# Scatters of a look-up table dealt out over GpSimd's waits, and a normalisation moved beside gathers, in a graph network on one core

## The chip, the cores and the metric

One core of a Trainium2 chip runs the whole program. The time is the device time of one execution in microseconds; the kernel before took 8495.75 us (median of three runs, 8495.09 to 8535.6). The engines are TensorE (PE), VectorE (DVE), ScalarE (ACT), GpSimd (POOL) and SyncE (SP). In this kernel GpSimd issues all indirect DMAs (gathers and scatters by an index), SyncE the plain ones.

## The reference

Four layers of a graph network over N = 50000 nodes of 64 values and E = 25000 edges (source, destination, attributes); each layer is x + layer(relu(normalise(x))). For the change the second and third matter:

```python
# layer 1, over pairs of nodes
i1 = tanh(i1 @ ii_W1 + ii_b1) @ ii_W2 + ii_b2
out = segment_sum(i1, idx_j, num_segments=N)
# layer 2: ten steps of propagation over the edges
deg = segment_sum(w, row); dinv = rsqrt(max(deg, 1e-12))
h = segment_sum((dinv[row] * w * dinv[col])[:, None] * h[col], row)
```

A node that is no edge's source keeps its row in the propagation; only sources have changing rows. The kernel holds these in slots (one for each edge, sorted by source), and a step of the propagation gathers for each edge the row of its other node, from a table that holds the N node rows and behind them the slots.

## The kernel before, in words

The program is a chain of stages. Each is a block in which every engine has its own instruction list; all start it together and meet at its end. An edge has a slot in an array of 128 partitions by T = 196 columns. An indirect DMA serves one column (128 rows), so a pass over all edges is 196 indirect DMAs of GpSimd.

In order: five sort steps (`sort_step`, lines 247 to 368) rank the edges by source and by destination and scatter their records; `build_order` (line 399) by source; layer 0 with three stages, `att_rows` (gathers of x rows in 14 chunks, computation by the other engines), `att_weights` (a maximum over all edges by a GpSimd all-reduce at line 855, then angles) and `att_sums`; `build_order` by destination; `k.recycle`, a block in which GpSimd resets its DMAs and clears the semaphores; layer 1 with `pair_weights` (loads and a few small products) and `pair_rows`, in which GpSimd alternates gathers with sends of finished rows (`gather_and_send`, line 1472; a send waits for the rows that VectorE made, line 1429); `k.recycle`; `locate`; `k.recycle`; `build_sums`; then `start_propagation`, `propagate`, and two more layers.

`locate` (line 1849) finds for each source the slot in which its row will be and writes it into place_of, a DRAM array of N integers that was filled with each node's own number in the last sort step (`own_rows`, line 1532). VectorE computes `last_row` (the node, or a number out of bounds) and `rows` (the slot) in a short chain, then GpSimd scatters them (line 1882) and waits for all. Beside it `NormNodes` (line 1566) normalises all N rows of x2 in 16 blocks of up to 128 x 26 x 64: SyncE loads a block, VectorE centres it, ScalarE squares it (line 533), VectorE sums, ScalarE takes the root (line 538), VectorE scales it (line 517), SyncE stores it into two tables.

`build_sums` (line 1972) gathers from place_of the place of each edge's other node (line 2000). Beside it VectorE and TensorE build matrices `sums` and degrees (line 2055), ScalarE takes a root and then multiplies 196 slices of `sums` by a scale (line 2041):

```python
for t in range(T):
    act.activation(sums[:, t, :], sums[:, t, :], ACT.Copy, scale=scale[:, t:t + 1]).then_inc(scaled, 1)
```

The columns of the records by source (`load_columns`, line 1844) are loaded by SyncE during `pair_rows`.

Of the kernel before, what the change touches and what calls it, by code (L numbers as in the profile page):

```python
# [7 lines left out]
P = 128  # L8
# [11 lines left out]
T = 196  # L20
# [378 lines left out]
def build_order(k, o, records):  # L399
# [3 lines left out]
    with ExitStack() as st:  # L403
# [10 lines left out]
        block = st.enter_context(nc.Block())  # L414

# [213 lines left out]
def layer0(k, a, o, x1):  # L629

    nc = k.nc
    with ExitStack() as layer:
# [4 lines left out]
        att_rows(k, a, o, xs, v, hs)  # L637
        att = k.sb("att", [P, T], F32, layer)
        att_weights(k, a, o, hs, att)
# [3 lines left out]
def att_rows(k, a, o, xs, v, hs):  # L643
# [4 lines left out]
    with ExitStack() as st:  # L648
# [33 lines left out]
        @block.gpsimd  # L682
        def _(pool):
            pool.engine_nop().then_inc(k.opened, 1)
            gather_rows(pool, k, a["x"], N - 1, [o.key, o.other], gb, idx, staged, landed, freed, 1)
# [124 lines left out]
def att_weights(k, a, o, hs, att):  # L810
# [5 lines left out]
    with ExitStack() as st:  # L816
# [168 lines left out]
def pair_weights(k, a, w):  # L985
# [8 lines left out]
    with ExitStack() as st:  # L994
# [17 lines left out]
        for q in range(2):  # L1012
# [7 lines left out]
                  (bs[:, 0:1], col(g("pi_b1"))), (bs[:, 1:2], col(g("pi_b2")))]  # L1020

# [66 lines left out]
def layer1(k, a, o, x1, x2, load_early):  # L1088

    nc = k.nc  # L1090
    with ExitStack() as st:
# [4 lines left out]
        pair_weights(k, a, w)  # L1096
        sender = Sender(k, st, o, scan)
        pair_rows(k, o, w, x1, x2, xs, scan, sender, load_early)


def pair_rows(k, o, w, x1, x2, xs, scan, sender, load_early):
# [3 lines left out]
    with ExitStack() as st:  # L1105
# [12 lines left out]
        rows_copied, cols_landed = k.sem("rows_copied", st), k.sem("cols_landed", st)  # L1118
# [14 lines left out]
        def _(pool):  # L1133
            pool.engine_nop().then_inc(k.opened, 1)
            gather_and_send(pool, k, x1, [o.other, o.key], gb, idx, staged, landed, freed, 1, sender, x2,
                            ready=(rows_copied, 16))

        @block.sync
        def _(sp):
# [4 lines left out]
            load_early(sp, cols_landed)  # L1144
            sp.wait_ge(cols_landed, 16)
# [326 lines left out]
def gather_and_send(pool, k, gather, idxs, stages, idx_stage, staged, landed, freed, per_turn, sender, table, ready=None):  # L1472
# [28 lines left out]
    if ready is not None:  # L1501

        pool.wait_ge(*ready)
# [5 lines left out]
    with pool.Fori(3, NIT) as i:  # L1509
# [22 lines left out]
def own_rows(k, st, block, place_of):  # L1532

    k.phase("own")
    Q = 125
    own = k.sb("own", [Q, N // Q], I32, st)
    copied, made = k.sem("copied", st), k.sem("made", st)

    @block.gpsimd
    def _(pool):  # L1540
        pool.iota(own[:, :], [[1, N // Q]], base=0, channel_multiplier=N // Q).then_inc(made, 1)

# [1545 lines left out]
```

## Time and profile before

| | |
|---|---|
| median of the runs | 8495.75 us |
| profiled execution | 8486.01 us, span 8484.2 us |
| GpSimd | busy 5814.1 us (69%) |
| TensorE | 3925.8 us (46%), weight loads 2848.9 us (34%) |
| VectorE | 3765.8 us (44%) |
| ScalarE | 1106.7 us (13%) |
| indirect DMAs' queue | 219936 packets, 10.4% of 16 engines |
| plain DMAs' queue | 336098 packets, 18.5% of 16 engines |

Busy shares are averages over all stages. A row of the timeline has start, duration, engine, line, operation, what is written and read, and in brackets how long the engine was idle before it and what ended that. Issuing an indirect DMA keeps GpSimd busy for about a microsecond; when its data lands is another matter.

### The profile page before, as it was taken

To read this page: it belongs to the slowest core of one execution; us is meant where nothing else is said; L and a number is where in the kernel's file an instruction comes from. 1 tells how busy PE (TensorE), PEld (TensorE's weight loads), DVE (VectorE), ACT (ScalarE), POOL (GpSimd) and SP (SyncE) were. 2 spreads that over 40 slices of the span, in tenths; PEclk is the share of its full clock that TensorE was granted. 3 is DMA by queue.
4 is the path that set the end of the run, shared out by engine and by line. 5 is a ranking of instruction groups with operands and counts; after the bars stand their busy time and mean duration, and the time that the engine had idled before them with its cause. 6 is when DMAs were issued, how large, how long until landed. Compare 5 with 4: busy or idle time off the path is not lost. (4 is left out here: it accounts for less than half of the span.)

```text
span 8484.2 us, 63921 instructions
## 1 busy us (share of the span) xinstructions
PE 3925.8 (46%) x17494; PEld 2848.9 (34%) x17494; DVE 3765.8 (44%) x7614; ACT 1106.7 (13%) x1936; POOL 5814.1 (69%) x5715
## 2 busy tenths in 40 slices
PE   5643201320066771400455565555655584981891
PEld 3221101220022330400444554445544464551560
DVE  7554203668456666403222222222222333881791
ACT  0000001220022222020111111111111121210210
POOL 1776776757577756777676776776767466787786
PEclk9576655665555655655555555555555567995995
DMA  0002001100121004103444444444444524224524
GB/s 8 6 14 73 6 6 28 25 17 14 58 49 22 21 15 142 44 17 104 127 145 144 134 137 142 146 144 133 133 144 144 180 75 122 53 17 91 136 17 74
DMA packets 556216, 658.82 MB, mean 78 GB/s; under 512 B 356361, under 2 KB 404851, under 8 KB 552254
## 3 DMA queue, kind: packets, MB, share of 16 engines
q1 hardware_dynamic: 336098, 507.44, 18.5%
q0 software_dynamic: 219936, 149.29, 10.4%
q8 instruction: 73, 1.20, 0.1%
q14 instruction: 109, 0.89, 0.0%
HBM read 376.68 MB, written 322.53 MB: 82 GB/s over the span
## 5 line engine op out<-in xcount | busy, mean ns | idle before, releaser
L2286 POOL DMA_INDIRECT prop_steps_rows<-table,cols_place x1960 | 1898.3, 969 | 784.4 <-issue 617.9
L2386 PE MATMUL prop_steps_ps<-prop_steps_rows,slots_sums 128*128 128x64 f32 x3920 | 874.6, 423 | 1584.3 <-DMA prop_steps_rows<-table,cols_place 1117.8
L2386 PEld LDWEIGHTS prop_steps_ps<-prop_steps_rows,slots_sums 128*128 128x128 f32 x3920 | 847.4, 331 | 1622.8 <-issue 945.2
L2471 DVE SCALAR_TENSOR_TENSOR prop_steps_ps<-prop_steps_old,cols_keep,prop_steps_ps 128x64 f32<-128x64 f32 x1960 | 391.1, 282 | 1599.9 <-PE prop_steps_ps L2386 1599.3
L2763 POOL DMA_INDIRECT base<-conv_rows_rows_all,spline_to x392 | 635.8, 1622 | 133.9 <-issue 124.9
L1488 POOL DMA_INDIRECT pair_rows_rows<-x,pair_rows_idx x392 | 430.8, 1099 | 126.5 <-issue 115.2
L191 POOL DMA_INDIRECT rec_src<-sort_rec_stage,sort_rec_idx x392 | 384.2, 980 | 136.6 <-issue 114.7
L191 POOL DMA_INDIRECT rec_dst<-sort_rec_stage,sort_rec_idx x392 | 384.0, 980 | 136.5 <-issue 114.7
L225 POOL DMA_INDIRECT att_rows_rows<-in_x_dram,att_rows_idx x392 | 374.8, 956 | 132.0 <-issue 120.8
L2829 PE MATMUL conv_rows_ps_m<-conv_rows_w,conv_rows_zt 128*128 128x320 f32 x1568 | 458.5, 436 | 3.0 <-DVE conv_rows_prod L2976 2.9
L2419 ACT ACTIVATE prop_steps_new<-prop_steps_ps 128x896 f32<-128x896 f32 (+3 forms) x160 | 131.8, 824 | 2103.8 <-DVE prop_steps_ps L2471 2103.6
L368 PE MATMUL sort_ps_x<-sort_hot,all_identb 128*128 x1568 | 314.0, 309 | 128.8 <-DVE sort_prod L330 127.4
L330 DVE SCALAR_TENSOR_TENSOR sort_prod<-sort_hot,sort_ps_x 128x256 f32<-128x256 f32 x784 | 308.0, 419 | 137.4 <-PE sort_ps_x L368 127.0
L1709 PEld LDWEIGHTS prop_steps_ps_o<-prop_steps_w,prop_steps_hidden 128*128 128x128 f32 x1600 | 324.0, 309 | 59.5 <-issue 59.5
L1709 PE MATMUL prop_steps_ps_o<-prop_steps_w,prop_steps_hidden 128*128 128x64 f32 x1600 | 340.6, 401 | 6.1 <-DVE prop_steps_both L1792 6.1
L2543 POOL DMA_INDIRECT xh<-slot_pass_both,cols_to x198 | 198.1, 1000 | 177.5 <-DVE slot_pass_both L517 120.2
L2829 PEld LDWEIGHTS conv_rows_ps_m<-conv_rows_w,conv_rows_zt 128*128 128x128 f32 x1568 | 284.5, 191 | 100.2 <-issue 8.0
L1234 PE MATMUL pair_rows_ps_i<-pairs_basis,pair_rows_ut 64*128 64x512 f32 x392 | 308.4, 928 | 3.0 <-DVE pair_rows_prod L1301 3.0
L191 POOL DMA_INDIRECT x<-att_sums_stage,att_sums_idx x196 | 251.1, 1281 | 82.9 <-issue 57.3
L1458 POOL DMA_INDIRECT x<-pair_weights_stage,pair_weights_send_idx x196 | 195.8, 999 | 148.3 <-DVE pair_weights_stage L1429 80.1
L2752 POOL DMA_INDIRECT conv_rows_rows_all<-xh,spline_odd_row x196 | 210.6, 1075 | 86.2 <-issue 59.4
L2752 POOL DMA_INDIRECT conv_rows_rows_all<-base,by_dst_other x196 | 208.4, 1063 | 70.8 <-issue 59.4
(504 smaller groups left out, 8270.8 us busy)
## 6 DMA issues: line engine op xcount, KB each, us to landing
prop_steps_old<-table SPq DMA_DIRECT2D x140, 448.0 KB
prop_steps_tot<-total SPq DMA_DIRECT2D x140, 448.0 KB
total<-prop_steps_tot SPq DMA_DIRECT2D x140, 448.0 KB, 3.1
table<-prop_steps_new SPq DMA_DIRECT2D x130, 448.0 KB, 2.8
prop_steps_rows<-table,cols_place POOLq DMA_INDIRECT x1960, 3.9
xh<-prop_steps_both SPq DMA_DIRECT2D x20, 1250.0 KB
table<-slots_yt SPq DMA_DIRECT2D x30, 832.0 KB, 6.6
base<-conv_rows_yt SPq DMA_DIRECT2D x130, 192.0 KB, 4.2
```

What stands on the lines that cost most here:

```text
L191: pool.indirect_dma_start(table, bass.IndirectOffsetOnAxis(ap=idx_stage[s][:, t:t + 1], axis=0), stages[s][:, t, :], None, bounds_check=li ...
L225: pool.indirect_dma_start(stages[s][:, t, g, :], None, table, bass.IndirectOffsetOnAxis(ap=idx_stage[s][:, g, t:t + 1], axis=0), bounds_ch ...
L368: last = pe.matmul(ps_x[h][:, 0:DIG], k.identb[:, :], hot[:, bass.ds(i * 14 + (j + q), 1), :].rearrange("p o d -> p (o d)"), start=False, ...
L1234: pe.matmul(ps_i[j][:, :], ut[:, ring, j * P:(j + 1) * P], w.basis[:, :], start=True, stop=True).then_inc(i_made, 1)
L1488: pool.indirect_dma_start(stages[s][:, t, g, :], None, gather, bass.IndirectOffsetOnAxis(ap=idx_stage[s][:, g, t:t + 1], axis=0), bounds_c ...
L1709: last = pe.matmul(self.ps_o[:, q * D:(q + 1) * D], self.hidden[:, ring, h, q % 2, q // 2 * P:(q // 2 + 1) * P], self.w1[:, h, :], start=h ...
L2286: pool.indirect_dma_start(gb[s][:, t, :], None, tables[q], bass.IndirectOffsetOnAxis(ap=pr.place[:, at:at + 1], axis=0), bounds_check=None ...
L2386: last = pe.matmul(sums_of(c, t, t + 1), sums[:, c * CH + t, :], gb[s][:, t, :], start=True, stop=True)
L2471: last = dve.scalar_tensor_tensor(out=cell, in0=old[s][:, t, :], scalar=pr.keep[:, c * CH + t:c * CH + t + 1], in1=cell, op0=ALU.mult, op1 ...
L2752: pool.indirect_dma_start(rows_all[:, t, :], None, rows, bass.IndirectOffsetOnAxis(ap=row_of[:, t:t + 1], axis=0), bounds_check=None, oob_ ...
L2763: pool.indirect_dma_start(base, bass.IndirectOffsetOnAxis(ap=spline.to[:, t:t + 1], axis=0), rows_all[:, t, :], None, bounds_check=None, o ...
L2829: pe.matmul(to[e], zt[:, ring, (2 * e + q) * P:(2 * e + q + 1) * P], w[:, q, :], start=q == 0, stop=False)
```

## The change

place_of's 196 scatters leave `locate` and are issued in eight portions by a new class `Places`: 20 in `build_order` by source and 24 in that by destination (there GpSimd had nothing to do), each followed by a wait until all scatters under the semaphore have landed (`finish`); 44 behind the gathers of `att_rows`; 16 behind the all-reduce of `att_weights`; 22 in `pair_weights`; and 25, 25 and the remaining 20 ahead of the last three sends of `pair_rows`, with a `finish` at its end. The rest of `locate` goes beside the last sort step's scatters, with the load of the columns; its three iotas and that of `own_rows` go into the first sort step. `locate` and one `k.recycle` are gone as stages. `NormNodes` goes into `build_sums`: SyncE loads and stores there, VectorE clears two buffers first and normalises behind its own chain, and ScalarE puts 12 or 13 of its 196 scalings ahead of each block's square and root.

```diff
+class Places:
+    def send(self, pool, k, count, limit=None):
+        limit, set_limit = bound_register(pool, k, N - 1) if limit is None else limit
+        set_limit()
+        for t in range(self.next, min(self.next + count, T)):
+            pool.indirect_dma_start(self.place_of, bass.IndirectOffsetOnAxis(ap=self.pr.last_row[:, t:t + 1], axis=0),
+                                    self.pr.rows[:, t:t + 1], None, bounds_check=limit, oob_is_err=False
+                                    ).then_inc(self.sent, 16)
+        self.next = min(self.next + count, T)
+    def finish(self, pool):
+        pool.wait_ge(self.sent, 16 * (self.next - self.begun))
...
 def build_order(k, o, records, places, count):
+        @block.gpsimd
+        def _(pool):
+            places.send(pool, k, count)
+            places.finish(pool)
...
 def att_rows(k, a, o, xs, v, hs, places):
+            gather_rows(pool, k, a["x"], N - 1, [o.key, o.other], gb, idx, staged, landed, freed, 1, limits=limits)
+            places.send(pool, k, 44, limits)
...
 def att_weights(k, a, o, hs, att, places):
             pool.partition_all_reduce(ends_all[:, :], ends[:, :], P, RMAX).then_inc(all_made, 1)
+            pool.wait_ge(all_made, 1)
+            places.send(pool, k, 16)
...
 def pair_weights(k, a, w, places):
+            places.send(pool, k, 22)
...
 def gather_and_send(pool, k, gather, idxs, stages, idx_stage, staged, landed, freed, per_turn, sender, table, ready, places):
+    places.send(pool, k, 25, (limit, set_limit))
     send(NCH - 3, NIT - 2, 1)
+    places.send(pool, k, 25, (limit, set_limit))
     send(NCH - 2, NIT - 1, 0)
+    places.send(pool, k, T, (limit, set_limit))
     send(NCH - 1, NIT - 1, 1)
     sender.send_end(pool, limit, table)
+    places.finish(pool)
...
 def build_sums(k, pr, sums, place_of, x2, ys):
+            nodes.sync(sp, x2, ys)
...
-            for t in range(T):
-                act.activation(sums[:, t, :], sums[:, t, :], ACT.Copy, scale=scale[:, t:t + 1]).then_inc(scaled, 1)
+            for c in range(nodes.BLOCKS):
+                for t in range(c * T // nodes.BLOCKS, (c + 1) * T // nodes.BLOCKS):
+                    act.activation(sums[:, t, :], sums[:, t, :], ACT.Copy, scale=scale[:, t:t + 1]).then_inc(scaled, 1)
+                nodes.scalar(act, c)
...
             ch = Chain(dve, chain)
+            nodes.clear(dve)
...
+            nodes.vector(dve, len(ys))
...
-            sort_step(k, None, (rec[d], place[d], k.rec_dram[d][1]), beside=lambda st, block: own_rows(k, st, block, place_of))
+            sort_step(k, None, (rec[d], place[d], k.rec_dram[d][1]), beside=beside_last)
-        locate(k, pr, place_of, x2, [tables[0][0:N, :], tables[1][0:N, :]])
-        k.recycle()
```

## Rows read from the trace of the kernel before

**Rows 1.** Groups by line, 3240 to 3516 us: shapes, count | busy, mean ns | idle.

```profile
L1882 POOL DMA_INDIRECT place_of<-slots_rows,slots_last_row x196 | 191.0, 974 | 67.0 <-issue 63.4 <-DVE slots_rows L1935 3.6
L533 ACT ACT_TABLE_LOAD x16 | 20.5, 1283 | 40.9 <-PEq L80 39.9
```

**Rows 2.** Timeline, GpSimd, end of the second sort step and start of the third.

```profile
463.07 0.98 POOL L191 DMA_INDIRECT rec_src<-sort_rec_stage,sort_rec_idx  x1 [0.30 <-issue]
...
472.70 0.20 POOL L181 COPY sort_rec_idx<-all_place_dst 128x14 int32<-128x14 int32 x1 [8.65 <-ACTq L245]
```

**Rows 3.** Timeline, VectorE, the order by source and the stage behind it.

```profile
1313.46 0.22 DVE L434 MEMSET order_keyx<- 128x198 f32 x1 [386.09 <-PEq L245]
...
1330.38 0.22 DVE L750 MEMSET att_rows_wbd<- 128x192 f32 x1 [0.61 <-POOLq L684]
```

**Rows 4.** Timeline, end of the attention rows, attention weights, start of the sums.

```profile
1840.99 0.95 POOL L225 DMA_INDIRECT att_rows_rows<-in_x_dram,att_rows_idx  x1 [0.30 <-issue]
...
1894.85 0.26 DVE L830 TENSOR_SCALAR att_weights_valid<-all_slot 128x196 f32<-128x196 int32 x1 [0.31 <-PEq L648]
...
1900.57 0.37 POOL L855 PARTITION_ALL_REDUCE att_weights_ends_all<-att_weights_ends  x1 [58.62 <-issue]
...
1904.52 6.80 DVE L573 CAST att_sums_one_mask<-by_src_mask 128x12740 uint8<-128x12740 bf16 x1 [0.89 <-PEq L816]
```

**Rows 5.** Timeline, VectorE, order by destination, pair weights, start of the pair rows.

```profile
2261.37 0.22 DVE L434 MEMSET order_keyx<- 128x198 f32 x1 [36.87 <-PEq L873]
...
2277.48 0.29 DVE L465 COPY by_dst_whole<-order_ps 65x128 f32<-65x128 f32 x1 [0.78 <-PE order_ps L429]
2287.67 0.17 DVE L1057 MEMSET pairs_first<- 128x128 f32 x1 [9.90 <-PEq L80]
...
2308.56 6.69 DVE L573 CAST pairs_sum_mask<-by_dst_mask 128x12544 uint8<-128x12544 bf16 x1 [0.52 <-PEq L994]
```

**Rows 6.** Timeline, GpSimd, the last three sends of the pair rows.

```profile
3088.68 0.22 POOL L1453 COPY pair_weights_send_idx<-by_dst_last_in 128x14 int32<-128x14 int32 x1
3110.17 1.69 POOL L1458 DMA_INDIRECT x<-pair_weights_stage,pair_weights_send_idx  x1 [21.28 <-DVE pair_weights_stage L1429]
...
3174.15 1.71 POOL L1458 DMA_INDIRECT x<-pair_weights_stage,pair_weights_send_idx  x1 [43.09 <-DVE pair_weights_stage L1429]
...
3208.45 1.70 POOL L1458 DMA_INDIRECT x<-pair_weights_stage,pair_weights_send_idx  x1 [15.74 <-DVE pair_weights_stage L1429]
```

**Rows 7.** Timeline, `locate`, `build_sums` and the start of the next stage.

```profile
3241.74 0.22 DVE L1912 MEMSET slots_after<- 128x196 f32 x1 [29.54 <-PEq L80]
...
3260.36 1.45 DVE L1563 MEMSET slots_xt<- 128x1664 f32 x1 [0.29 <-issue]
...
3268.78 1.89 DVE L491 TENSOR_REDUCE slots_ln_sum<-slots_xt 128x26 f32<-128x1664 f32 x1 [6.98 <-DMA slots_xt<-x]
...
3437.06 1.89 DVE L517 SCALAR_TENSOR_TENSOR slots_yt<-slots_xc,slots_ps_ln 128x1664 f32<-128x1664 f32 x1
...
3518.04 0.29 DVE L2047 COPY sums_other<-cols_rec 128x196 int32<-128x196 int32 x1 [79.09 <-PEq L80]
...
3618.51 0.17 DVE L2087 TENSOR_SCALAR cols_share<-sums_over_root 98x2 f32<-98x2 f32 x1
3775.75 0.27 DVE L2175 MEMSET prop_init_zeros<- 128x256 f32 x1 [157.07 <-POOLq L2126]
...
3776.45 1.01 POOL L2137 DMA_INDIRECT prop_init_rows<-x,cols_from  x1 [9.95 <-PEq L2109]
```

**Rows 8.** Timeline, ScalarE, in `build_sums`.

```profile
3618.11 57.30 ACT L2041 ACTIVATE slots_sums<-slots_sums,sums_scale 128x128 f32<-128x128 f32 x196
```

**Rows 9.** Timeline, VectorE, from the first block's root to the second's centring.

```profile
3276.86 0.32 DVE L512 RECIPROCAL slots_ps_ln<-slots_ln_sd 128x26 f32<-128x26 f32 x1 [0.29 <-ACT slots_ln_sd L538]
...
3281.16 1.89 DVE L494 TENSOR_TENSOR slots_xc<-slots_xt,slots_ps_ln 128x1664 f32<-128x1664 f32 x1
```

**Rows 10.** Scatters of the attention sums by tile: least/median/most ns, first and last start.

```profile
L191 POOL DMA_INDIRECT x<-att_sums_stage,att_sums_idx x196: 967/977/3072, 1926.8 to 2248.8; - x196
```

More of the change, by code:

```diff
@@ L1529, in _, with own_rows @@
         sp.wait_ge(copied, 16)
-def own_rows(k, st, block, place_of):
+OWN_ROWS = 125
+def own_rows(k, st, block, counts, place_of):
     k.phase("own")
[L1535 to L1541, printed above, removed]
+    copied = k.sem("copied", st)
     @block.sync
     def _(sp):
-        sp.wait_ge(made, 1)
-        sp.dma_start(place_of.rearrange("(p j) o -> p (j o)", p=Q), own[:, :]).then_inc(copied, 16)
+        sp.dma_start(place_of.rearrange("(p j) o -> p (j o)", p=OWN_ROWS), counts.nodes[:, :]).then_inc(copied, 16)
         sp.wait_ge(copied, 16)
@@ L1846, in load_columns @@
     sp.dma_start(pr.rec[:, :, :], records.rearrange("(t p) w -> p t w", p=P)[:, :, 0:3]).then_inc(landed, 16)
-def locate(k, pr, place_of, x2, ys):
-    nc = k.nc
-    k.phase("slots")
-    with ExitStack() as st:
-        key, head, tail, over, last, last_in, tmp, inside, at_end = (
-            k.sb(n, [P, T], F32, st) for n in ("key", "head", "tail", "over", "last", "last_in", "tmp", "inside", "at_end"))
-        after = k.sb("after", [P, T], F32, st)
-        on = k.sb("on", [P, T + 1], F32, st)
-        pick_head, pick_tail = (k.sb(n, [P, P], F32, st) for n in ("pick_head", "pick_tail"))
-        rows, own, apart, last_row, ahead = (k.sb(n, [P, T], I32, st) for n in ("rows", "own", "apart", "last_row", "ahead"))
-        upper = k.sb("upper", [HB, T], F32, st)
-        tail_t, head_t, over_t = (k.sb(n, [HB, 2], F32, st) for n in ("tail_t", "head_t", "over_t"))
-        ps_h, ps_e = (k.pb(n, [P, 512], F32, st) for n in ("ps_h", "ps_e"))
-        ps_x = [k.pb(f"ps_x{n}", [P, 512], F32, st) for n in range(4)]
-        opened, counted, shifted, chain, key_made, ends_made, flags_made, turned, located, sent = (
-            k.sem(n, st) for n in ("opened", "counted", "shifted", "chain", "key_made", "ends_made", "flags_made",
-                                   "turned", "located", "sent"))
-        k.opened = opened
-        nodes = NormNodes(k, st)
-        block = st.enter_context(nc.Block())
@@ L1871, in _, with __init__, make @@
+class Counts:
+    def __init__(self, k, st):
+        k.phase("counts")
+        self.own, self.apart, self.ahead = (k.sb(n, [P, T], I32, st) for n in ("own", "apart", "ahead"))
+        self.nodes = k.sb("nodes", [OWN_ROWS, N // OWN_ROWS], I32, st)
+    def make(self, k, st, block):
+        k.phase("counts_made")
+        counted = k.sem("counted", st)
         @block.gpsimd
         def _(pool):
-            pool.engine_nop().then_inc(opened, 1)
-            pool.iota(own[:, :], [[1, T]], base=N, channel_multiplier=TC).then_inc(counted, 1)
@@ L1894, in _ @@
-        @block.scalar
-        def _(act):
-            nodes.scalar(act)
-        @block.tensor
-        def _(pe):
-            pe.wait_ge(key_made, 4)
-            pe.matmul(ps_h[:, 0:T], pick_head[:, :], key[:, :], start=True, stop=True)
-            pe.matmul(ps_e[:, 0:T], pick_tail[:, :], key[:, :], start=True, stop=True).then_inc(ends_made, 1)
-            pe.wait_ge(flags_made, 1)
-            for n, x in enumerate((tail, head, on, over)):
-                for b in range(2):
-                    last_ = pe.transpose(ps_x[n][0:HB, b * P:(b + 1) * P], x[:, b * HB:(b + 1) * HB], k.ident[:, :])
-            last_.then_inc(turned, 1)
@@ L2003, in _ @@
             pool.wait_ge(landed, 16 * T)
+        @block.sync
+        def _(sp):
+            nodes.sync(sp, x2, ys)
         @block.tensor
```

233 lines of the change are left out of this document (135 added, 98 removed).

## The prediction
> **What bounds the kernel now.** I read the page first. GpSimd is busy for 69% of the span and no other engine for half, but that is an average over some twenty stages; the change touches seven of them, so I read the stages. Every stage is a block: all engines start it together, and it ends when the last of them ends. So in each stage I asked of the timeline which engine ended last, and what GpSimd did meanwhile.
>
> The stage that fills place_of (`locate`) is GpSimd alone: the groups by line show 196 scatters of 974 ns with 63.4 us of issue time between them [rows 1], (191.0 + 63.4)/196 = 1.30 us each, and the single rows further on stand 1.28 us apart. I use 1.28. VectorE normalises nodes beside them and is done at 3437.06 + 1.89 = 3439.0 us, 79 us before the next stage begins at 3518.04 [rows 7].
>
> A second price is seen only at the boundaries. Where GpSimd's last act was an indirect DMA, the next stage begins 8.65 us after that DMA left the engine: 463.07 + 0.98 = 464.05, next instruction at 472.70 [rows 2]; 9.95 us after the gathers of places [rows 7]. Where VectorE or ScalarE ended the stage and GpSimd had long been quiet, the same boundary costs 0.5 to 0.9 us (idle 0.61 in [rows 3], 0.89 in [rows 4], 0.52 in [rows 5]). I call the long one the settling of GpSimd. It stays hidden as long as GpSimd stops 8 us before the others.
>
> **Part 1: what goes.** `locate` as a stage of its own, from 3241.74 to 3518.04, its clearing of semaphores with it: -276.3 us [rows 7]. Its short VectorE chain (17 us, to the first clearing at 3258.6) and the load of the columns now lie beside the last scatters of the sort. That stage has 196 GpSimd DMAs at the same pace, some 250 us, so I cost it at nothing; if that cover were gone it would cost those 17 us and a load. The iota of own rows leaves the end of the sort: the boundary was 8.65 us or slightly more there either way, nothing. Four short iotas in the first sort step lie ahead of a load that GpSimd waits for there, while VectorE ranks: nothing. Taking the columns' load out of the pair rows frees SP and DMA in a stretch where GpSimd still issues gathers at its own pace, nothing.
>
> **Part 2: what the scatters cost where they are put.** Each count is 1.28 us times its number from the moment GpSimd is free, then 8.5 us of settling, against the stage's old end.
>
> Order by source, 20: the stage begins at 1313.46; 25.6 us of scatters end at 1339; settled 1347.4. The next stage began at 1330.38 [rows 3]. +17.0.
>
> Attention rows, 44: the last gather leaves at 1841.94; 56.3 us of scatters end at 1898.3; settled 1906.8, against 1894.85 [rows 4]. +12.0. Here they fill a real hole of 53 us; only 3.5 us of issue and the settling stick out.
>
> Attention weights, 16: they wait for the all-reduce, 1900.57 + 0.37 [rows 4]; from 1901.2, 20.5 us end at 1921.5, settled 1930.0, against 1904.52. +25.5. GpSimd was idle until 1926.8 here, but VectorE begins the next stage at 1904.52 and that start is what moves; moving 20.5 us of scatters costs more than they take.
>
> Order by destination, 24: begins 2261.37; 30.7 us end at 2291.8, settled 2300.3, against the old end of 2277.48 + 0.29 + 0.5 = 2278.3 [rows 5]. +22.0. The clearing of semaphores behind it, to 2287.67, stays.
>
> Pair weights, 22: begins 2287.67, 28.2 us end at 2315.6, settled 2324.1, against 2308.56 [rows 5]. +15.6.
>
> Last pair rows, 25, 25 and 20: GpSimd is free at 3088.9 and has three waits for VectorE, of 21.28, 43.09 and 15.74 us, before its sends [rows 6]. The first 25 take 32 us, so the send of 3110.17 starts at 3122; it takes 19 us as before (14 of 1.28 and a slow first one) and ends at 3141. The next 25 end at 3173.3, when its wait ended anyway (3174.15); with the copy of indices, no longer hidden, it starts 0.5 us late and ends at 3193.0. The last 20 end at 3218.6 and the last send starts at 3219.7 instead of 3208.45. +11.3. Its settling was there before. VectorE doesn't wait for the late sends: it takes each of the two stage buffers again two chunks later, and there are only three.
>
> Together 17.0 + 12.0 + 25.5 + 22.0 + 15.6 + 11.3 = +103.4 us. Five times 8 us of it are settling; the other 63 us are scatters that stick out, so some 190 of 251 us find holes.
>
> No row shows the settling where GpSimd doesn't wait for its DMAs to land (attention rows, attention weights, pair weights). Lower end: no settling, 8 us less each, -24 in all. Upper end: the settling is the 9.95 of [rows 7], +1.45 five times: +7. I take the 8.5, since three of the six have the wait and the boundary is the same code.
>
> **Part 3: the normalisation beside the gathers of places.** The gathers end at 3776.45 - 9.95 = 3766.5 and the next stage begins at 3775.75 (VectorE's row) [rows 7]. VectorE's own chain of that stage ends at 3618.51 + 0.17 = 3618.7. Ahead of it come now two clearings of 1.45 us with their gaps, 3.3 us [rows 7]. Behind it come 16 blocks, which in `locate` took 3268.78 to 3438.95, 170.2 us, some waits for loads included [rows 7]. So VectorE ends at 3618.7 + 3.3 + 170.2 = 3792.2. The last store is small; its landing lies between nothing and the 8.65 us that landing and settling take together in [rows 2], and I take 3.5. With 0.6 for the boundary the next stage begins at 3796.3. +20.5. The cover that the gathers gave is thus used up, and GpSimd's settling, over at 3775, is hidden. Bounds: a block that waits for no load takes 3281.16 - 2.15 - 3268.78 = 10.2 us (2.15 is the sum and the mean ahead of the centring), sixteen 164, 6 less [rows 7, 9]; with the store, from +11 to +26. The other end is rival B.
>
> ScalarE must fit 12 or 13 scalings between two squares of the normalisation. They take 57.30/196 = 0.29 us each [rows 8], 3.6 us a block, and the table load 1.28 [rows 1]. The hole for them: VectorE has the root at 3276.86 and the next block centred at 3281.16 + 1.89 = 3283.05, 6.2 us [rows 9]. 4.9 fit into 6.2, so nothing is added. If another table load came between root and scalings it would be 6.2 in 6.2, still about nothing. ScalarE's row of 196 scalings follows a square root without a load in it. The Trainium skill (ScalarE: Activation LUTs, "Table sets: the hidden batching unit") says that cheap functions such as copy are in every set; by it too there is no further load, and the sum stays.
>
> **The sum.** -276.3 + 103.4 + 20.5 = -152.4 us. The profiled execution took 8486.0 us (span 8484.2): 8333.6. The median of the three runs is 9.7 us above it; the changed kernel will be measured by its median, so I add half of that: 8338 us, 1.9% faster.
>
> **Rivals.**
> A: an engine that issues and doesn't wait has no settling. For it: what settles may be the wait for landing, which three of the six lack. Against: the end of the block is the same code in all, and unlanded DMAs can hardly settle sooner. -24: 8314.
> B: the normalisation is stretched by ScalarE: the scalings of a block stand ahead of its square and meet the 6.2 us hole late, for instance as the root comes late. Each block then pays the 3.6 us of scalings: 16 x 3.6 = +58: 8396. Against: 1.3 us of slack each block, and more where VectorE waits for a load.
> C: a stage's end doesn't hold the others for GpSimd's unfinished scatters, so only the pair rows and part 3 cost: -276.3 + 11.3 + 20.5: 8246. Against: at each boundary in [rows 3 to 5] the engines start within a microsecond of each other after the last had ended.
> D, the other side: VectorE keeps GpSimd from writing descriptors. All windows used are full, so each stretch of a scatter is paid in full: the gain of 152 us is gone once a scatter takes 152/196 = 0.78 us more, 1.75 us for the 0.97. Scatters of 3.07 us are in the trace [rows 10], among the attention sums where VectorE works with few gaps; were all like that, 2.1 x 196 = +412 us: 8750. Against: the median in [rows 10] is still 0.977, and the 196 of `locate` stood beside the normalisation and beside copies and averaged 0.974 [rows 1]. The Trainium skill (SBUF — State Buffer, "Who interferes with whom") has the rule behind it: a copy, cast or scalar operation of VectorE in a two-port mode and GpSimd shut each other out for a whole instruction. The trace agrees at most in single rows such as that one.
>
> **How the numbers follow.** Forecast 62% (own range 8310 to 8365), A 14%, B 11%, C 9%, D 4%. The range runs from 8290 to 8395: it leaves out C, D and the far side of B, some 15 to 20%. A change under 0.5% (42 us, about what a measurement of this kernel can't tell from none) needs 110 us more cost than summed, or two rivals together: 3%. Slower by over 0.5% needs D: 3%. Faster 94%.
>
> **What would show it.** Right: the six stages end 17, 12, 25, 22, 16 and 11 us later than they did, with GpSimd last in each and 8.5 us empty behind it; the scatters at 0.97 us; the stage of the places ends by VectorE's chain, about 20 us behind GpSimd's last gather plus settling. Wrong in a term: 0.6 us behind the scatters of the pair weights (A); VectorE waiting over 1.7 us for each square (B); stages that keep their length (C); scatters of 1.7 us or more (D).

## The result, and the profile after

The changed kernel takes 8397.59 us in the median of four runs (8371.35, 8392.55, 8402.64, 8411.92), the kernel before 8495.42 us in four: an estimated ratio of 0.9871 with a 95% interval of 0.9836 to 0.9906, 1.3% faster (the quotient of the two medians is 0.9885). The forecast was 8338 us. The side is right; of the 157 us of gain forecast, 98 came by the medians. The median lies 3 us above the range that I gave, 8290 to 8395; the ratio, put on the median before, gives 8386 us, which lies in it. Ratios leave out executions more than 1.5% above the kernel's fastest, medians do not, and as a low-clock loop can make nearly that much by itself, I give the single times wherever they spread.

The profiled executions are 8484.2 us (before) and 8400.9 us (after) long, 83.3 apart where the sum said 152.4. The table has the lengths of the stages, read from the first and last instruction of each block in the traces. `look_1` is a second execution of the changed kernel; `fit` and `warm_fit` are kernels of the next section.

```
stage, us                 before   after   look_1      fit   warm_fit   forecast for after
first sort step            173.7   169.8    190.5    170.1      191.2   as before
order by source             16.9    30.5     30.8     19.0       18.9   +17.0
attention rows             564.5   572.7    572.8    564.9      564.7   +12.0
attention weights            9.7    30.5     30.6      9.9       10.0   +25.5
attention sums             356.8   356.0    355.9    365.1      365.1   as before
order by destination        17.0    35.9     36.3     20.1       20.3   +22.0
pair weights                21.0    31.9     32.3     25.8       25.6   +15.6
pair rows                  929.3   943.0    936.4    987.9      979.4   +11.3
locate and its clearing    276.4       0        0        0          0   -276.3
build_sums                 257.6   347.8    272.2    345.2      270.8   +20.5
slot_pass                  353.7   382.0    356.6    363.9      355.7   as before
```

The six stages with scatters grew by 86.2 us in all (forecast 103.4). `build_sums` grew by 90.2 (forecast 20.5): that is the miss. `slot_pass`, untouched, was 28.3 us longer in this execution; it has 354 to 382 us in the traces of all these kernels, none of which edits it. The first sort step, in which only four short iotas of GpSimd are new, has 170 to 191 us. TensorE's granted clock goes with the length in both, as windows of the traces show. Columns: stretch and its length, then busy us and count for PE, PEld, DVE, ACT and POOL, the granted clock (1.00 is 2.4 GHz, 0.50 is 1.2 GHz), DMA share, GB/s. The clock is a mean over the stretch. The first sort step, before and look_1:

```profile
22.52:196.22 173.70, 108.13 (x598) 62.93 (x598) 136.51 (x409) 0.00 (x0) 7.52 (x7) 0.94 0.02 7
29.45:219.98 190.53, 137.13 (x598) 65.66 (x598) 140.23 (x410) 0.00 (x0) 8.69 (x11) 0.64 0.02 6
```

`slot_pass` to the start of the next stage, before and after:

```profile
6739.65:7095.42 355.77, 243.07 (x1300) 197.01 (x1300) 116.74 (x141) 90.96 (x170) 198.07 (x198) 0.62 0.28 103
6634.63:7018.73 384.10, 271.83 (x1300) 219.47 (x1300) 116.74 (x142) 91.08 (x170) 198.23 (x198) 0.57 0.27 95
```

TensorE's same 598 and 1300 records are busy 29 us longer at the lower mean clock, and the stages are 17 and 28 us longer. VectorE's and GpSimd's busy time in `slot_pass` hardly changes. No run tests this by an edit; it is read from the traces alone.

The scatters themselves, after, by line (columns as in [rows 1]):

```profile
L1899 POOL DMA_INDIRECT place_of<-cols_rows,cols_last_row x196 | 197.1, 1006 | 93.1 <-issue 58.5 <-ACTq L403 18.7 <-ACTq L1003 15.1
...
L2037 POOL DMA_INDIRECT cols_place<-place_of,sums_other x196 | 185.2, 945 | 74.4 <-issue 62.4 <-DVE sums_key L2092 12.1
```

1006 ns where `locate` had 974 [rows 1]: VectorE beside them hardly stretches them.

Timeline of after, VectorE and GpSimd at the boundaries of [rows 3 to 5]:

```profile
1309.41 0.22 DVE L439 MEMSET order_keyx<- 128x198 f32 x1 [237.88 <-PEq L245]
...
1334.61 0.97 POOL L1899 DMA_INDIRECT place_of<-cols_rows,cols_last_row  x1 [0.30 <-issue]
1339.91 0.20 POOL L219 COPY att_rows_idx<-by_src_key 128x14 int32<-128x14 int32 x1 [4.33 <-POOLq L689]
...
1903.06 0.97 POOL L1899 DMA_INDIRECT place_of<-cols_rows,cols_last_row  x1 [0.30 <-issue]
...
1912.54 0.26 DVE L837 TENSOR_SCALAR att_weights_valid<-all_slot 128x196 f32<-128x196 int32 x1 [12.07 <-PEq L653]
...
1939.26 0.97 POOL L1899 DMA_INDIRECT place_of<-cols_rows,cols_last_row  x1 [0.30 <-issue]
1943.06 6.80 DVE L578 CAST att_sums_one_mask<-by_src_mask 128x12740 uint8<-128x12740 bf16 x1 [21.37 <-PEq L823]
1943.15 6.76 POOL L181 COPY att_sums_idx<-by_src_last_in 128x14 int32<-128x14 int32 x1 [2.92 <-ACTq L882]
...
2372.41 0.97 POOL L1899 DMA_INDIRECT place_of<-cols_rows,cols_last_row  x1 [0.30 <-issue]
2376.72 6.69 DVE L578 CAST pairs_sum_mask<-by_dst_mask 128x12544 uint8<-128x12544 bf16 x1 [7.69 <-PEq L1003]
```

In each stage GpSimd's scatter is the last work, and the other engines begin only behind it, as forecast; so the stage's end does hold for GpSimd, and rival C is out. But the gap behind the last scatter is not one size: 1339.91 - 1335.58 = 4.3 us, 1912.54 - 1904.03 = 8.5, 1943.06 - 1940.23 = 2.8, 2376.72 - 2373.38 = 3.3. I had costed 8.5 each time. In the pair rows GpSimd's sends start late, as forecast; here are the first scatters of sends and GpSimd's last DMA of the stage. Before:

```profile
3069.68 1.03 POOL L1458 DMA_INDIRECT x<-pair_weights_stage,pair_weights_send_idx  x1 [0.81 <-POOL pair_weights_send_idx L1453]
...
3227.07 0.97 POOL L1464 DMA_INDIRECT x<-pair_weights_row,by_dst_last_over  x1 [0.30 <-issue]
```

After:

```profile
3140.43 1.02 POOL L1470 DMA_INDIRECT x<-pair_weights_stage,pair_weights_send_idx  x1 [0.81 <-POOL pair_weights_send_idx L1465]
...
3193.78 0.98 POOL L1470 DMA_INDIRECT x<-pair_weights_stage,pair_weights_send_idx  x1 [0.78 <-POOL pair_weights_send_idx L1465]
...
3249.01 0.99 POOL L1470 DMA_INDIRECT x<-pair_weights_stage,pair_weights_send_idx  x1 [0.79 <-POOL pair_weights_send_idx L1465]
...
3294.84 0.98 POOL L1470 DMA_INDIRECT x<-pair_weights_stage,pair_weights_send_idx  x1 [0.78 <-POOL pair_weights_send_idx L1465]
...
3314.13 0.97 POOL L1476 DMA_INDIRECT x<-pair_weights_row,by_dst_last_over  x1 [0.30 <-issue]
```

Timeline of after, VectorE in `build_sums`, to be held against [rows 7, 9]:

```profile
3323.61 1.45 DVE L1573 MEMSET sums_xt<- 128x1664 f32 x1 [42.99 <-PEq L80]
...
3326.71 0.20 DVE L2091 COPY sums_other<-cols_rec 128x196 int32<-128x196 int32 x1
...
3382.40 1.37 DVE L2099 TENSOR_SCALAR pair_rows_sums<-sums_ps_k,sums_key,sums_w_all 128x128 f32<-128x128 f32 x4 [2.05 <-PE sums_ps_k L2061]
3385.82 1.37 DVE L2099 TENSOR_SCALAR pair_rows_sums<-sums_ps_k,sums_key,sums_w_all 128x128 f32<-128x128 f32 x4 [2.04 <-PE sums_ps_k L2061]
...
3504.60 1.89 DVE L496 TENSOR_REDUCE sums_ln_sum<-sums_xt 128x26 f32<-128x1664 f32 x1
...
3510.28 1.89 DVE L505 TENSOR_REDUCE sums_ln_ssq<-sums_ln_sq 128x26 f32<-128x1664 f32 x1 [1.66 <-ACT sums_ln_sq L538]
...
3666.76 1.89 DVE L522 SCALAR_TENSOR_TENSOR sums_yt<-sums_xc,sums_ps_ln 128x1664 f32<-128x1664 f32 x1
3671.12 0.27 DVE L2220 MEMSET prop_init_zeros<- 128x256 f32 x1 [2.48 <-POOLq L2171]
```

And the same loop in the trace of before:

```profile
3560.05 1.36 DVE L2055 TENSOR_SCALAR slots_sums<-sums_ps_k,sums_key,sums_w_all 128x128 f32<-128x128 f32 x4 [0.42 <-PE sums_ps_k L2020]
3561.84 1.36 DVE L2055 TENSOR_SCALAR slots_sums<-sums_ps_k,sums_key,sums_w_all 128x128 f32<-128x128 f32 x4 [0.42 <-PE sums_ps_k L2020]
```

The loop of 49 groups that builds the matrices has a period of 1.79 us before and 3.42 us after. VectorE's own part is the same 1.37; what grew is its wait for TensorE, 0.42 to 2.05. The chain ahead of the normalisation (3326.71 to 3504.60) is therefore 177.9 us long instead of 3518.04 to 3618.68, 100.6 [rows 7]. The blocks behind it run as forecast or a little better: (3668.65 - 3504.60)/16 = 10.25 us each, no loads waited for, VectorE waiting 1.66 us for a square. ScalarE's scalings fit into the hole worked out from [rows 8, 9]: 12 of them take 3.60 us, end at 3516.15, and the next square begins at 3518.89. The table load of 1.28 us that I had counted into that hole is gone: `locate` had 32 of them in its 16 blocks, these 16 blocks have none. No run shows why, and it changed nothing in the sum.

```profile
3512.42 0.23 ACT L543 ACTIVATE sums_ln_sd<-sums_ln_var 128x26 f32<-128x26 f32 x1 [2.17 <-DVE sums_ln_var L511]
3512.55 3.60 ACT L2083 ACTIVATE pair_rows_sums<-pair_rows_sums,sums_scale 128x128 f32<-128x128 f32 x12
3518.89 1.59 ACT L538 ACTIVATE sums_ln_sq<-sums_xc 128x1664 f32<-128x1664 f32 x1 [2.75 <-DVE sums_xc L499]
```

Why TensorE is slow there stands in the windows. The columns are as in the windows above. Before:

```profile
3530.00:3600.00 70.00, 70.00 (x629) 70.00 (x629) 53.58 (x158) 0.00 (x0) 52.94 (x56) 1.00 0.02 2
```

After:

```profile
3340.00:3480.00 140.00, 140.00 (x658) 140.00 (x658) 56.04 (x164) 0.00 (x0) 103.54 (x111) 0.50 0.02 1
```

By the profile TensorE never pauses in either window. Before, it has 629 matmul records in 70 us at 2.4 GHz; after, 658 in 140 us at 1.2 GHz. Nothing in the loop was edited.

### The profile page after: what moved, and what is told of

It reads as the page before. It is cut to its first block and busy times, and to the rows that moved or that the text cites. A ratio compares the mean times of both kernels' runs of the same rounds, so it can differ in the third digit from the quotient of the medians.

```text
span 8400.9 us, 63829 instructions
## 1 busy us (share of the span) xinstructions
PE 4047.3 (48%) x17494; PEld 2961.8 (35%) x17494; DVE 3765.1 (45%) x7614; ACT 1066.9 (13%) x1905; POOL 5791.1 (69%) x5715
## 5 line engine op out<-in xcount | busy, mean ns | idle before, releaser
L2431 PE MATMUL prop_steps_ps<-prop_steps_rows,pair_rows_sums 128*128 128x64 f32 x3920 | 874.6, 423 | 1580.3 <-DMA prop_steps_rows<-table,cols_place 1087.0
L2431 PEld LDWEIGHTS prop_steps_ps<-prop_steps_rows,pair_rows_sums 128*128 128x128 f32 x3920 | 847.4, 331 | 1619.5 <-issue 911.0
L1500 POOL DMA_INDIRECT pair_rows_rows<-x,pair_rows_idx x392 | 403.4, 1029 | 126.5 <-issue 115.2
L2182 POOL DMA_INDIRECT prop_init_rows<-x,cols_from x196 | 186.4, 951 | 158.0 <-PEq L2154 97.1
L2797 POOL DMA_INDIRECT conv_rows_rows_all<-xh,spline_odd_row x196 | 209.7, 1070 | 86.2 <-issue 59.4
```

What stands on the lines that cost most here:

```text
L1500: pool.indirect_dma_start(stages[s][:, t, g, :], None, gather, bass.IndirectOffsetOnAxis(ap=idx_stage[s][:, g, t:t + 1], axis=0), bounds_c ...
L2431: last = pe.matmul(sums_of(c, t, t + 1), sums[:, c * CH + t, :], gb[s][:, t, :], start=True, stop=True)
L2797: pool.indirect_dma_start(rows_all[:, t, :], None, rows, bass.IndirectOffsetOnAxis(ap=row_of[:, t:t + 1], axis=0), bounds_check=None, oob_ ...
```

## The experiments

The kernel before, on the chips of these runs, had medians of 8498.61 (13 runs), 8487.2 (10), 8499.63 (9) and 8496.88 us (9). Their single times spread over 28 us (8484.52 to 8512.02) in the first of these sets and over 54 to 68 us in the other three.

**after_again**: the changed kernel once more.

> The changed kernel as it is, once more. Theory 1 (the level of TensorE's clock in the stage of the places is not tied to the change, but now exposed): in another execution the 49 groups of the matrices' loop may run at 1.79 us each instead of 3.41; then the stage is about 270 us instead of 348 and the whole about 8320. If the loop runs at 3.41 again, the stage is 348 us. Theory 2 (the change itself slows the loop, by the node loads beside it or by what stands ahead): 3.41 us in every execution, 348 us.

Median 8366.65 us: 8293.71, 8333.61, 8399.69, 8423.36, ratio 0.9786 (0.9755 to 0.9817). The kernel before spread over 28 us in 13 runs on the same chip, the changed one over 130 us in four. Its fastest lies some 44 us below the forecast of 8338. The profiled one, 8398.0 us, has the loop at clock 0.50 and `build_sums` at 347.7 again.

**nodes_moved**: the kernel before, with part 3 alone (in outline).

```
 def locate(...):        # keeps its 196 scatters
-    nodes.scalar / nodes.vector / nodes.sync
 def build_sums(...):
+    nodes.clear(dve) ahead of the keys; nodes.vector behind pr.share
+    12 or 13 scalings and one nodes.scalar in turn
```

> The kernel before with the normalisation alone moved beside the gathers of places; the 196 scatters stay in their own stage. That stage keeps its 276 us (GpSimd alone sets it), so nothing is gained. Theory 1: the stage of the places grows by 20 us with TensorE at 2.4 GHz in the loop and by 90 us at 1.2 GHz: 8505 or 8575 in all. Theory 2: always 90, 8575. Rival 3 (the loss came from elsewhere, the scatters or the slot pass): within 5 us of the kernel before.

Median 8553.2 us, ten runs from 8494.6 to 8608.68; ratio 1.0059 (1.003 to 1.0088). Part 3 by itself gives nothing back, as `locate` and its clearing keep their length (276.4 from 3233.34 to 3509.70), so its price is seen bare: `build_sums` 347.8 us against 257.6, the same +90 as in the full change. Windows of its loop:

```profile
3530.00:3680.00 150.00, 150.00 (x705) 149.95 (x704) 60.09 (x176) 0.00 (x0) 111.09 (x119) 0.50 0.02 1
```

So the time lost in `build_sums` belongs to part 3 and not to the scatters, and the wide spread comes with part 3 too: 114 us here, against 28 us of the kernel before on the same chip.

**woven**: the changed kernel, with the first eight of the sixteen blocks cut into four pieces each and put into VectorE's waits of the loop (in outline). ScalarE takes these eight blocks ahead of its root.

```
             for n in range(T // Q):
                 dve.wait_ge(spread_out, n + 1)
                 ... four tensor_scalar of the group
+                if n: next(pieces, None)      # sum+mean | centre | variance | scale
-            nodes.vector: blocks 0 to 15
+            nodes.vector: blocks 8 to 15
```

> The changed kernel with the first 8 of 16 node blocks put into the gaps of the matrices' loop on VectorE, one piece of about 2 us behind each group; ScalarE squares these ahead of its root. If VectorE only waits for TensorE in that loop (2.05 us of each 3.41), the pieces cost nothing there at 1.2 GHz and the loop keeps 167 us; behind it 11 us and 8 blocks of 10.3 us: the stage is 167 + 14 + 82 + 4 = 267 us instead of 348, in all about 8315. At 2.4 GHz the loop would be bound by VectorE, 49 x 3.4 = 165: the same 267. If the normalisation itself were slow, not the loop ahead of it, the stage stays at 340 or more.

Median 8327.21 us, four runs within 18 us (8318.67 to 8336.65), ratio 0.9803 (0.9786 to 0.9819); `build_sums` 273.7 us. TensorE's loop was at the low level here as well, and as slow as in the changed kernel's trace; VectorE's timeline and the windows show what became of its waits:

```profile
3366.58 1.36 DVE L2125 TENSOR_SCALAR pair_rows_sums<-sums_ps_k,sums_key,sums_w_all 128x128 f32<-128x128 f32 x4
3367.86 1.87 DVE L1654 TENSOR_REDUCE sums_ln_sum<-sums_xt 128x26 f32<-128x1664 f32 x1
3369.77 0.19 DVE L1655 TENSOR_SCALAR sums_ps_ln<-sums_ln_sum 128x26 f32<-128x26 f32 x1
3369.99 1.37 DVE L2125 TENSOR_SCALAR pair_rows_sums<-sums_ps_k,sums_key,sums_w_all 128x128 f32<-128x128 f32 x4
```

```profile
3360.00:3500.00 140.00, 140.00 (x658) 140.00 (x657) 114.48 (x219) 15.32 (x17) 103.69 (x110) 0.50 0.43 147
```

The groups still stand 3.41 us apart (3366.58, 3369.99), TensorE is at 140 of 140 us as in the changed kernel, but VectorE does 114 us of work in the window instead of 56. Half the normalisation (8 blocks of 10.25 us, 82 us) has become nearly free: 74 us of the stage are gone. So VectorE's waits in a loop held by TensorE's clock are where the time was lost, and the clock need not be raised to get it back.

**fit**: the changed kernel with the scatters dealt out otherwise, to price one scatter in each place.

```
-order by source 20 and a wait for their landing, attention rows 44, attention weights 16, attention sums  0
+order by source 12 without that wait, attention rows 38, attention weights  0, attention sums 16
-order by destination 24, pair weights 22, pair rows 25 + 25 + 20
+order by destination 12, pair weights 15, pair rows 30 + 40 + 33
```

> The changed kernel with the scatters dealt out otherwise: 12 (not 20) in the order by source and no wait for them there, 38 (44) in the attention rows, none (16) in the attention weights but 16 at the start of the attention sums, where GpSimd waits for VectorE's first rows, 12 (24) in the order by destination, 15 (22) in the pair weights, and 30, 40 and 33 (25, 25, 20) before the last sends. By 1.28 us a scatter that sticks out: order by source -10, attention rows -8, attention weights -20, attention sums 0, order by destination -15, pair weights -9, pair rows +42; together -20 us. If a scatter costs what it costs wherever it stands, nothing changes.

Median 8388.28 us (8372.63 to 8415.14), ratio 0.9884 (0.9861 to 0.9908): against a kernel whose times lie 130 us apart no difference can be told from that, so the stages decide (table above). Eight scatters fewer in the order by source: 11.6 us less; twelve fewer in the order by destination: 15.8 less; 33 more in the last pair rows: 44.8 more. That is 1.45, 1.32 and 1.36 us a scatter, what changes at the stages' ends included (in the pair rows some 5 us): there each scatter costs about what GpSimd needs for it. Seven fewer in the pair weights gave 6.1 us, 0.87 each. Sixteen at the head of the attention sums cost 9.2, not nothing as I had expected: GpSimd's wait for VectorE's first rows is only some 15 us long there (1949.9 to 1965.3 in the trace of after), and behind it GpSimd sends rows with few pauses to the stage's end. One row more, GpSimd and VectorE at that head:

```profile
1906.50 7.04 POOL L1900 DMA_INDIRECT place_of<-cols_rows,cols_last_row  x1 [4.41 <-ACTq L881]
1913.84 0.97 POOL L1900 DMA_INDIRECT place_of<-cols_rows,cols_last_row  x1 [0.30 <-issue]
```

```profile
1905.67 6.80 DVE L579 CAST att_sums_one_mask<-by_src_mask 128x12740 uint8<-128x12740 bf16 x1 [0.89 <-PEq L824]
```

The first scatter lasts 7.04 us and ends about a microsecond after VectorE's cast does (1912.47): a single case of what rival D says of all.

Taken together, `fit` saved 8 us in its stages where 20 were expected.

**warm**: the changed kernel with eight products of 128 columns more on TensorE, whose result nobody reads, ahead of its wait for the keys.

```
 @block.tensor
+            for _ in range(8):
+                pe.matmul(ps_x[:, 0:P], k.ones[:, :], k.ident[:, :], start=True, stop=True)
             pe.wait_ge(ready, 2)
```

> The changed kernel with eight extra TensorE products of 128 columns in fp32 ahead of the matrices' loop of build_sums, which start while VectorE still makes the keys. Theory 1 (the loop's level of TensorE's clock is a matter of the execution, not of what TensorE did just before): the loop has a period of 1.8 us at granted clock 1.0 or 3.4 us at 0.5 as before, in some executions each; the profiled one is at 0.5 more likely than not (five of five traces of the changed stage were), stage 348 us, and the timed runs lie apart by 50 us and more, median 8370 to 8400 us. Theory 2 (the loop runs at 0.5 because TensorE stands still ahead of it, so a little work there lifts it): period 1.8 us, granted clock 1.0, stage about 270 us, all times between 8290 and 8320 us.

Median 8322.31 us (8309.47, 8315.74, 8328.88, 8342.94), ratio 0.9806 (0.9783 to 0.9828). `build_sums` took 270.7 us. Windows of the loop:

```profile
3370.00:3440.00 70.00, 70.00 (x629) 70.00 (x628) 53.58 (x158) 0.00 (x0) 52.84 (x57) 1.00 0.02 2
```

**look_1 and look_2**: the changed kernel as it is, for a trace of either length.

> The changed kernel once more, for a trace of the other kind. Theory 1 (the loss against the forecast is the level of TensorE's clock in the matrices' loop): if the time is near 8295 to 8335 us, the trace shows the loop of 49 groups at granted clock 1.0 with a period near 1.8 us and build_sums near 270 us; if it is near 8400 us, the period is 3.4 us at 0.5 and the stage 348 us. Theory 3 (the spread of the times comes from another stage): build_sums is 348 us at either time.

> As for the look before: the same kernel, the same two readings. Theory 1: build_sums' length and the time move together, 348 us with 8400 us or about 270 us with about 8320 us. Theory 3: they do not.

The times were 8314.06 and 8408.09 us, one of each kind. Windows and timeline of look_1; the first two windows are the start of its loop:

```profile
3344.00:3348.00 4.00, 3.73 (x17) 3.58 (x17) 1.78 (x7) 0.00 (x0) 2.92 (x3) 0.50 0.76 260
3350.00:3354.00 4.00, 4.00 (x39) 4.00 (x37) 2.82 (x9) 0.00 (x0) 3.09 (x4) 1.00 0.03 3
...
3360.00:3430.00 70.00, 70.00 (x629) 70.00 (x629) 53.57 (x159) 0.00 (x0) 52.92 (x57) 1.00 0.02 2
```

```profile
3343.83 0.20 DVE L2091 COPY sums_other<-cols_rec 128x196 int32<-128x196 int32 x1
...
3445.44 1.89 DVE L496 TENSOR_REDUCE sums_ln_sum<-sums_xt 128x26 f32<-128x1664 f32 x1
...
3612.64 0.27 DVE L2220 MEMSET prop_init_zeros<- 128x256 f32 x1 [2.49 <-POOLq L2171]
```

Windows of look_2:

```profile
3370.00:3510.00 140.00, 140.00 (x658) 140.00 (x658) 55.99 (x164) 0.00 (x0) 103.63 (x110) 0.50 0.02 1
```

One program in two executions: the chain ahead of the normalisation takes 101.6 us in look_1 (178 in the trace of after), and the stage 272.2 us in look_1 and 347.8 in look_2. The 75.6 us between the stages are four fifths of the 94 us between the times. This is the direct evidence: the loss is the loop's clock, and it differs between executions of one kernel. So the change doesn't slow the loop in every execution (theory 2 of after_again), and theory 3 is out. Whether the change makes the low level more frequent than it was stays open: of the kernel before there is one trace, at 1.00.

The loop starts at 0.50 in look_1 too; the level rises a few microseconds in, after TensorE was busy for 3.73 of 4 us. In the trace of fit it rose there as well (mean 0.86 from 3324 to 3328), but was back at 0.50 from 3332 on. How long TensorE stood still ahead of the loop does not decide it: 47 us in after (0.50 throughout), 73 us in look_1 (1.00) and 267 us in the trace of before (1.00).

**warm_again**: the kernel warm, timed again, as the ten times known of the changed kernel (seven at 8371 us or more, three at 8334 or less) asked for more than four.

> The same kernel as warm, timed again. Theory 2 (the eight extra products ahead of the loop raise TensorE's clock for the whole loop): every time between 8300 and 8345 us, the matrices' loop at granted clock 1.0 with a period of 1.8 us, stage 271 us. Theory 1 (the level is a matter of the execution; of ten times of the changed kernel as it is, three were at or under 8334 us): about four of six times at 8370 us or more.

8301.53, 8306.45, 8310.59, 8326.63, 8327.18 and once 8380.38 us; median 8318.61, ratio 0.9779 (0.9756 to 0.9803). The one at 8380 is the profiled one, and its windows show the level being lost:

```profile
3334.00:3340.00 6.00, 5.33 (x45) 5.14 (x44) 4.01 (x12) 0.00 (x0) 4.47 (x6) 0.94 0.74 283
3340.00:3350.00 10.00, 10.00 (x49) 10.00 (x49) 4.11 (x12) 0.00 (x0) 7.56 (x9) 0.50 0.03 2
```

The extra products had raised the clock, the first groups ran at the high level, and then it fell, with TensorE busy 5.33 of the first window's 6 us, and did not rise again in the loop. `build_sums` is 344.1 us. Against the changed kernel's seven times of 8371 us or more in ten, the two sets of warm have one in ten: the extra work helps, as far as so few times can say, without making sure.

**fit_woven** and **warm_fit**: the kernels woven and warm, each with the scatters dealt out as in fit.

> The woven kernel (first eight blocks of the normalisation in the gaps of the matrices' loop) with the other dealing out of the scatters (12, 38, 0, 16 in the attention sums, 12, 15 and 103 in the last pair rows). If what the two runs measured adds up: the woven run's 8327 us less the 8 us that the other dealing out saved in its stages (its trace against the changed kernel's), 8319 us. If the dealing out cost something elsewhere (its median was 8388 against 8367 of the changed kernel, with wide spreads): 8335 to 8350 us.

Median 8312.23 us (8304.1 to 8323.74), ratio 0.9795 (0.9779 to 0.9811), `build_sums` 274.0.

> The warm kernel with the other dealing out of the scatters (12, 38, 0, 16 in the attention sums, 12, 15, 103). Theory 2: the warm run's 8322 us less the 8 us of the dealing out, 8314 us, all times within 8295 to 8335 us, the loop at granted clock 1.0 in the trace. Theory 1: times on both sides of 8350 us, as fit by itself, whose four were 8373 to 8415 us.

Median 8297.11 us (8287.12 to 8312.23), ratio 0.9761 (0.9737 to 0.9785), `build_sums` 270.8, loop at the high level. This is the fastest median of the versions that compute everything, 1.2% below the changed kernel's 8397.59. The other dealing out gave 15 us (against woven) and 21 us (against warm_again) here where its stages say 8; the rest is no larger than what the first sort step varies by with its clock (170 to 191 us in the table).

**no_degrees**: the changed kernel without the products of one column. It leaves out the degrees and puts the weights in their place, so its outputs are other ones.

```
             for n in range(T // Q):
                 ... four products that spread a key over 128 columns
-                if n > 0:
-                    degrees(n - 1)          # four products of one column
-            degrees(T // Q - 1)
-            dve.tensor_copy(deg[:, :], ps_d[:, 0:T])
+            dve.tensor_copy(deg[:, :], w_all[:, :])
```

> The changed kernel with the 196 products of one column (392 records, L2054, the degrees) left out of the matrices' loop; the degrees are taken from the weights instead, so the outputs are others. At granted clock 0.5 those products take half of TensorE's period (83.8 of 184 us). If the loss against the forecast is TensorE's work at the low level and nothing else: the period falls to 1.8 to 2.1 us at either level, the stage is 268 to 285 us, the median 8310 to 8335 us and the times lie within 40 us of one another. If it is the products of one column themselves that let the clock fall: the same, and the loop's granted clock is 1.0 in the trace. If something other than TensorE holds the loop (VectorE's reading of PSUM, the gathers' writes): period above 2.5 us, stage above 300 us.

Median 8302.02 us (8293.33 to 8334.83), ratio 0.9773 (0.9748 to 0.9797). `build_sums` 265.6 us, now ended by GpSimd. Windows:

```profile
3365.00:3415.00 50.00, 40.51 (x281) 33.58 (x279) 49.33 (x149) 0.37 (x1) 37.81 (x41) 1.00 0.02 1
```

VectorE is busy 49.33 of 50 us: without those products it is the bound and TensorE has room, 40.5 of 50. The level is 1.00, and one trace can't say that it always is. Whether the loop would keep its pace at 0.50 was not seen either; the five times lie within 42 us. The stage is far below the 300 us at which something other than TensorE's work would have held the loop.

## Why the prediction was right, and where it was not

- **`locate` gone, -276.3**: -276.4 measured. The columns' chain beside the sort's scatters cost nothing that shows. What I had not costed is the block of constants, 9.75 us instead of 3.27; GpSimd stands still for 6.78 us in it, which no row explains, and nodes_moved, without the scatters' part, does not have it.
- **Scatters that stick out**: GpSimd last in all six stages, 1.28 us apart, right in kind. In size +13.6, +8.2, +20.9, +18.9, +10.9 and +13.7, together 86.2 against 103.4. The term that was mis-sized is the settling: I took one price, 8.5 us, from boundaries behind 196 transfers [rows 2]. Behind 20, 16 and 22 scatters it was 4.3, 2.8 and 3.3; behind 436 transfers in the attention rows it was the forecast 8.5. In the order by destination, behind 24, it was 4.3 as well (last scatter to 2330.5, stage to 2334.8). That is 19 us less than costed. Rival A forecast 24 us less, but for another reason, no settling where GpSimd doesn't wait for its scatters to land. Of the three stages without the wait one had the full 8.5, and the two others only about a microsecond less than the two with it; that A's size came close is luck.
- **Pair rows**: +13.7 against the +11.3 worked out from [rows 6], in look_1 +7.1, and that closeness is luck in part. Counted from the send before them, the last three sends start 12.9, 4.1 and 15.6 us later than before, where the working had 12, 0.5 and 11.3. Against that, the gap from GpSimd's last DMA to the first instruction behind the clearing fell from 13.7 us (3228.04 to 3241.74) to 8.5 (3315.10 to 3323.61), and I had taken it as unchanged.
- **The normalisation, +20.5: the step that failed; +90.2 measured.** The working took VectorE's chain ahead of the normalisation at the length that the trace of before shows, 100.6 us; it measured 177.9. In it stood a loop that TensorE paces, at clock 1.00 with PE busy through the whole window. The rest, clearing 3.1, blocks 164.1 and boundary 2.5, is 8 us below what I had. The term was right for one state of the loop only: 272.2 in look_1 is +14.6, inside my bounds of +11 to +26. At the other level the 49 groups come to 49 x (3.42 - 1.79) = 80 us more by their periods, of which 77 were measured in the chain. Before, 148 us of gathers lay over the chain's end (3618.7 to 3766.5), so either level would have cost nothing: the cover was used up without asking what it had been hiding. I costed the normalisation against a chain of one profiled execution and gave it the chance of 11% only to be stretched by ScalarE (rival B). The blocks ran at 10.25 us, and B did not happen: its 8396 us lies within 2 us of the measured median, and this is chance. That the ratio puts the time inside my range is luck too: the range reached that high for B's sake, and the mechanism that used it was in no rival. The trace before had the warning in it, PE at 70.00 of 70 us while VectorE, whose chain I was costing, waited for it in every group.
- **Rival C** is out: every boundary waited. **Rival D** is out as a whole: 196 scatters of 1006 ns, whatever [rows 10] had let one fear. The one scatter of 7.04 us in fit is its mechanism in one place, and the dealing out of the changed kernel has no scatter under that cast. What lies under it is GpSimd's copy of indices, 6.76 us at 1943.15; the next such copy, with no cast beside it, takes 0.22. The Trainium skill (SBUF — State Buffer, "Who interferes with whom") says that a cast of VectorE can run in a two-port mode, and that it then shuts a GpSimd instruction that came later out for the whole of its length. These rows agree.
- **Everything else** adds 16.7 us in this pair of executions (-83.3 + 276.4 - 86.2 - 90.2): `slot_pass` 28.3, the block of constants 6.5, and all other stages -18. In look_1 `slot_pass` is 2.9 and the first sort step 16.8 us above before. As the windows above show, these lengths go with the granted clock, so a single pair of traces says little about the sum to some 20 us.

## What to carry to other kernels

Before work is put behind a chain that another stage's transfers covered, price that chain at the worst pace that it can have: look at which engine paces its loop and at that engine's granted clock, and work the sum at both levels. A spread of times far wider than before the edit (130 us in four runs against 28 in thirteen) is a hint that an unsteady stretch has come into the open, but a few runs can miss it: the first four of the changed kernel spread over only 41 us. The repair that held is to put work into the waits of the unsteady loop (woven, 18 us of spread) rather than behind it. And work dealt into holes is free only up to the hole: beyond it each scatter cost 1.3 to 1.45 us in most places, and a little less in two where part of it still found cover.

## What the hardware showed that I had not expected

- One loop of TensorE ran at granted clock 1.00 in some executions, from a few microseconds after its start to its end, and at 0.50 throughout in others, with PE busy 100% in both windows. Of the changed kernel's four traces one was at 1.00. PE's busy share doesn't tell which; the count of records in the window does (629 in 70 us against 658 in 140). The first sort step and `slot_pass` vary with the clock as well. The Trainium skill (TensorE: Matmul & The Clock Gate, "Part 1: The HAM clock gate") says that the low clock is the default and that sustained activity releases it; look_1 agrees (0.50, then 1.00 a few microseconds into the loop), the trace of the changed kernel differs, with 140 us at 0.50 in which the profile shows PE without a pause, and the measurement decides. With eight more products ahead of the loop, one of 15 times was above 8343 us (warm, warm_again and warm_fit), of the changed kernel's ten seven. The level was lost again inside the loop in two traces (warm_again and fit). What tips it was not settled.
- GpSimd's end of a block costs time that depends on its transfers and not by a simple count: 4.3 us or less behind 12 to 24 of them, 8.5 behind 196 and behind 436, but 4.5 at the end of the changed kernel's pair rows (659) and 9.9 at that of fit's (692). What sets it stays open.
